# Filler products between the first chunks of a decoder layer, and three subtractions moved from GpSimd to DVE

## What was changed

Two further groups of five "warm" products are put into TensorE's order, one after the last product of chunk 0 and one after the last product of chunk 1. The lower halves of w_v for chunks 1 to 3 are made by DVE, with the same subtraction, and GpSimd makes none. For chunks 2 and 3 the split of x now comes before the split of w_v in the list. The waits follow.

```diff
-WARM = 10
+WARM = (10, 5, 5)
...
-    do(("warm",), ("x_split", 0), ("wv_split", 0), ("w_split", 0), at(M0, "v", 0, parts=4)[0:1])
+    do(("warm", 0), ("x_split", 0), ("wv_split", 0), ("w_split", 0), at(M0, "v", 0, parts=4)[0:1])
     do(at(M1, "v", 1, parts=4)[0:1], at(S0, "v", 2, parts=4)[0:1], at(S1, "v", 3, parts=4)[0:1])
-    do(at(O0, "k", 0, parts=4)[0:1], at(O1, "q", 0, parts=4)[0:1], ("x_split", 1), ("wv_split", 1), ("w_split", 1))
-    do(at(M1, "v", 1, parts=4)[1:2], ("wv_split", 2), at(S1, "v", 3, parts=4)[1:2], ("x_split", 2))
+    do(at(O0, "k", 0, parts=4)[0:1], at(O1, "q", 0, parts=4)[0:1], ("warm", 1), ("x_split", 1), ("wv_split", 1), ("w_split", 1))
+    do(at(M1, "v", 1, parts=4)[1:2], ("x_split", 2), at(S1, "v", 3, parts=4)[1:2], ("wv_split", 2))
     do(at(M0, "v", 0, parts=4)[1:2], at(O0, "k", 0, parts=4)[1:2], at(S0, "v", 2, parts=4)[1:2])
-    do(at(O1, "q", 0, parts=4)[1:2], at(M0, "v", 0, parts=4)[2:3], ("w_split", 2), ("wv_split", 3), ("x_split", 3))
+    do(at(O1, "q", 0, parts=4)[1:2], ("warm", 2), at(M0, "v", 0, parts=4)[2:3], ("w_split", 2), ("x_split", 3), ("wv_split", 3))
...
-            sp.wait_ge(v_first_ready, 1)
-            sp.wait_ge(v_split_ready, KD - 1)
+            sp.wait_ge(v_split_ready, KD)
...
-            for c in range(1, KD):
-
-                pool.wait_ge(hi_ready, halves.after(("wv_split", c)))
-                pool.tensor_tensor(wqkv[1][:, c, 2 * D:], w_raw[:, c, 2 * D:], wqkv[0][:, c, 2 * D:],
-                                   ALU.subtract).then_inc(v_split_ready, 1)
...
-                if kind == "wv_split" and name[1] == 0:
-
-                    lower(wqkv[1][:, 0, 2 * D:], w_raw[:, 0, 2 * D:], wqkv[0][:, 0, 2 * D:], name).then_inc(v_first_ready, 1)
+                if kind == "wv_split":
+                    c = name[1]
+                    lower(wqkv[1][:, c, 2 * D:], w_raw[:, c, 2 * D:], wqkv[0][:, c, 2 * D:], name).then_inc(v_split_ready, 1)
...
-                    for _ in range(WARM):
+                    for _ in range(WARM[name[1]]):
                         pe.matmul(ps[W0][:, 0:P], ones[:], ones[:], start=True, stop=True)
...
-                            if c == 0:
-                                pe.wait_ge(v_first_ready, 1)
-                            else:
-                                pe.wait_ge(v_split_ready, c)
+                            pe.wait_ge(v_split_ready, c + 1)
```

More of the change, by code:

```diff
@@ L335, in decoder_layer @@
     hi_ready, split_ready, v_split_ready = sem("hi_ready"), sem("split_ready"), sem("v_split_ready")
-    v_first_ready = sem("v_first_ready")
     max_ready, inverted, inv_copied = sem("max_ready"), sem("inverted"), sem("inv_copied")
```

## The computation

```python
def _L0_attn_ref(x, w_qkv, w_o):
    b, t, d = x.shape                      # 4, 512, 512
    qkv = (x @ w_qkv).reshape(b, t, 3, H, DH)
    q, k, v = (qkv[:, :, 0], qkv[:, :, 1], qkv[:, :, 2])
    scores = jnp.einsum('bqhd,bkhd->bhqk', q, k) * scale
    scores = jnp.where(causal[None, None], scores, -jnp.inf)
    attn = jax.nn.softmax(scores, axis=-1)
    out = jnp.einsum('bhqk,bkhd->bqhd', attn, v).reshape(b, t, d)
    return out @ w_o
...
x = _layernorm(x + _L0_attn_ref(x, L0_attn_w_qkv, L0_attn_w_o), axis=-1)
x = _layernorm(x + _L0_xattn_ref(x, ctx_1024, ...), axis=-1)
x = _layernorm(x + _L0_ffn_ref(x, ...), axis=-1)
```

## Baseline

| | before |
|---|---|
| three runs, us | 148.6, 148.82, 149.46 |
| profiled execution, us | 149.81 |
| its slowest core and span, us | core 5, 148.0 |
| busy share of that span | PE 91%, DVE 72%, ACT 64%, POOL 5% |
| chain that ended last, by engine | PE 72%, DMA 11%, DVE 7% |

### Profiler output for the unedited kernel

The page is one execution under the profiler, slowest core; times in us unless marked ns, Lnnn a source line. Parts: engine busy times, 40 slices in busy tenths (PEclk is TensorE's granted clock), DMA queues, the critical chain, the costliest instruction groups (busy, mean ns, idle before and its releaser), DMA issues.

```text
span 148.0 us, 2915 instructions; the slowest of 8 cores (143.7 to 148.0 us)
## 1 busy us (share of the span) xinstructions
PE 135.4 (91%) x1050; PEld 99.7 (67%) x1050; DVE 106.9 (72%) x206; ACT 94.6 (64%) x187; POOL 7.4 (5%) x17
## 2 busy tenths in 40 slices
PE   7957999999999999789999999998999999999950
PEld 7735787676865795475596465543777959899840
DVE  0344857095789897999896888669669988856871
ACT  3347622669979579999865785928967535672800
POOL 0004500000000000000000020002000000000021
PEclk9997799999999999999999999999999999999997
DMA  5899979999996004997000000293000000000012
GB/s 147 173 292 339 339 281 340 301 332 361 330 330 219 2 0 126 364 263 283 0 0 4 0 2 4 91 312 166 0 0 0 4 0 0 4 0 0 4 49 93
DMA packets 5053, 20.57 MB, mean 139 GB/s; under 512 B 816, under 2 KB 1072, under 8 KB 3376
## 3 DMA queue, kind: packets, MB, share of 16 engines
q1 hardware_dynamic: 5040, 20.38, 42.7%
HBM read 19.86 MB, written 0.52 MB: 138 GB/s over the span
## 4 chain that ended last, share of the span: by engine, by line
PE 72%; DMA 11%; DVE 7%; issue 3%; ACT 2%; SPq 1%; POOL 1%; POOLq 0%; DVEq 0%; ACTq 0%
PE banks L892 7%; PE banks L815 6%; PE banks L816 6%; DMA w_raw<-w_v 6%; PE banks L817 6%; PE banks L941 5%; DMA down_raw<-down 5%; PE banks L963 5%; PE banks L953 5%; PE banks L879 4%; PE banks L977 4%; PE banks L918 4%; PE banks L902 3%; PE banks L958 2%; PE banks L928 2%
## 5 line engine op out<-in xcount | busy, mean ns | idle before, releaser
L498 ACT ACTIVATE exps<-banks,neg_max 128x512 f32<-128x512 f32 (+1 forms) x32 | 18.3, 582 | 7.0 <-DVE neg_max L669 7.0
L669 DVE TENSOR_REDUCE neg_max<-banks 128x2 f32<-128x1024 f32 (+1 forms) x16 | 14.7, 952 | 7.2 <-PE banks L882 7.2
L892 PE MATMUL banks<-ident,exps 128*128 128x128 f32 x96 | 12.9, 275 | 1.3 <-DVE oT L692 1.3
L892 PEld LDWEIGHTS banks<-ident,exps 128*128 128x128 f32 x96 | 10.7, 140 | 3.5 <-issue 1.9
L815 PE MATMUL banks<-xT_lo,wqkv_hi 128*128 128x512 f32 (+1 forms) x32 | 11.6, 361 | 1.7 <-DVE wqkv_lo L584 1.7
L817 PE MATMUL banks<-xT_hi,wqkv_hi 128*128 128x512 f32 (+1 forms) x32 | 10.8, 337 | 0.0
L816 PE MATMUL banks<-xT_hi,wqkv_lo 128*128 128x512 f32 (+1 forms) x32 | 10.8, 336 | 0.0
L474 ACT ACTIVATE absolute<-down_raw 128x2048 bf16<-128x2048 f32 x4 | 7.7, 1915 | 3.4 <-DMA down_raw<-down 3.3
L584 DVE TENSOR_TENSOR wqkv_lo<-w_raw,wqkv_hi 128x1024 fp32r<-128x1024 f32 (+1 forms) x5 | 5.6, 1117 | 5.8 <-ACT wqkv_hi L462 5.7
L815 PE MATMUL banks<-wqkv_lo,xT_hi 128*128 128x512 f32 x16 | 7.8, 486 | 1.3 <-POOL wqkv_lo L433 1.0
L515 ACT COPY probsT<-banks 128x512 f32<-128x512 f32 x14 | 7.8, 601 | 1.5 <-PE banks L892 1.5
(11 more groups left out here) (137 smaller groups left out, 303.2 us busy)
## 6 DMA issues: line engine op xcount, KB each, us to landing
gate_raw<-gate SPq DMA_DIRECT2D x4, 1024.0 KB, 18.4
up_raw<-up SPq DMA_DIRECT2D x4, 1024.0 KB, 22.0
down_raw<-down SPq DMA_DIRECT2D x4, 1024.0 KB, 8.9
w_raw<-w_qk SPq DMA_DIRECT2D x4, 512.0 KB, 9.7
x_raw<-x_T SPq DMA_DIRECT2D x4, 256.0 KB, 8.4
w_raw<-w_v SPq DMA_DIRECT2D x4, 256.0 KB, 9.0
wo_raw<-w_o SPq DMA_DIRECT2D x1, 1024.0 KB, 6.2
ctx_raw<-ctx_T SPq DMA_DIRECT2D x1, 512.0 KB, 12.7
```

The costliest lines, as they stand in the source:

```text
L498: act.activation(exps[s][:, j, :], src[:, 0:Q if s == 0 else T], ACT.Exp, bias=neg_max[:, g, s, j:j + 1], accum_out=sums_of[:, g, s, j:j + ...
L669: dve.tensor_reduce(neg_max[:, g, s, j - 1:j + 1], every_bank[:, QUAD[j - 1]:QUAD[j] + 1, 0:Q if s == 0 else T], AX_X, ALU.max, negate=Tru ...
L892: ins = pe.transpose(out[:, at:at + P], exps[s][:, j, pos * P:(pos + 1) * P], ident[:])
```

## Measured

The kernel now needs 0.84% more time.

The changed kernel takes 149.81 us (median of 20 runs), the kernel before 148.76 us in 20 runs beside it: ratio 1.0084, 95% interval 1.0057 to 1.0112. It is slower. (The ratios, and the means and counts over many runs further down, leave out executions in which one die, four of the cores, ran at a lower clock, or which took over 1.5% more than the kernel's fastest; so a ratio isn't the quotient of two medians.)

A forecast was written before the change was run, and what follows sets the result against it. TensorE, fed chunk by chunk by ScalarE, DVE and GpSimd, was taken as the bound. About -0.4 us on dipped cores and +1.1 to +1.3 on others, still below the slowest's 147.6, gave 148.5 us, range 147.3 to 149.9.

The forecast's parts named there:

- The clock dips behind TensorE's gaps, and the first group keeps it up: First chunks: low clock slows eight products, costing about 1.6 us; cores 5 and 0 gain 1.6 if the group prevents it.
- The strongest way to slower: First chunks: gap before 10.88 us stays, clock falls on some core, both groups paid, 150.0 us; slower by over 0.5%: 0.23.
- The second group costs 1.1 us on every core: After chunk 1: TensorE has no gap there, so the five fillers add 1.1 us on every core.
- The first group fits the gap, and DVE's earlier half gives nothing more: After chunk 0, core 5: fillers run from about 12.05 to near 13.2 us, where chunk 1 starts anyway; earlier w_v gains nothing.
- The sum: Core spans: about -0.4 us on dipped cores, +1.1 to +1.3 on others, ending at 146.3 to 147.1, below the slowest's 147.6.
- A shift in the first chunks reaches the end one for one: First copy of v to end: spans follow its start almost one for one (20.84 and 145.0 us; 22.65 and 148.0).
- DVE has room for three more subtractions: DVE, first chunks: three w_v subtractions fit; the last w_qk loads still decide when the up weights may come in.

## Review

### Why the prediction was wrong

The forecast was no change to speak of, 148.5 us; measured were 149.81 us against 148.76 us, 0.84% slower. The main cause: the second group of five filler products, after chunk 1, stands where TensorE has no gap, and its time goes into the span of every core. It takes 1.12 us on the chain that ended last (16.48 to 17.60 us on core 5), and with it all eight cores need 4.2 us from the end of chunk 1 to the first product of chunk 3, where the kernel before needs 3.1 us on five cores and about 3.5 on three that wait for data there. Added to a kernel with the subtractions on DVE and no filler behind chunk 0, it raised the time from 148.61 to 149.35 us. Both groups with the subtractions left on GpSimd took 149.75 us against 148.39 us before; the subtractions on DVE without the groups took 148.61 us, 0.35% more than before by the ratio (interval 0.09 to 0.6%). So the fillers bring most of the loss.

Point by point:

- *The clock dips behind TensorE's gaps, and the first group keeps it up.* Right, though not on every core. Before, cores 5 and 0 fell to the lower of the two levels (0.50, 1.2 GHz) from about 13.3 to 16.7 us, after TensorE had stood idle (on core 5 at 9.2 to 10.9 and 12.2 to 13.2 us), and the products of chunk 1 took them 5.5 us instead of 3.9. In the profiled executions every core whose mean granted clock was under 0.9875 had such a dip, and no other core had. By that mark, 44 of 264 core spans in kernels without the first group dipped (the kernel before; the subtractions on DVE with no filler, and with the second group alone), and 12 of 232 with it. In the kernel before, marked cores average 146.4 us and the others 144.8, so a dip costs its core 1.6 us, as forecast.
- *The strongest way to slower: the clock falls all the same on some core and both groups are paid on top, 150.0 us.* This came true in part. In 6 of 18 runs of the changed kernel the slowest core was a marked one, and these took 150.0 us in the mean; but the other 12 took 149.6, so it is not the main cause.
- *The second group costs 1.1 us on every core.* Right, measured 1.12 on the chain, and about 1.0 us net, as some cores waited for data at that place before.
- *The first group fits the gap, and DVE's earlier half gives nothing more.* Right for the sum, but the two parts of the change spend the same gap. The group covers the gap that GpSimd left (0.99 us from chunk 0's end to chunk 1, mean of eight cores); with the subtraction on DVE and no filler that gap is 0.38 us. From chunk 0's end to chunk 1's it is 4.91 us after, and 4.9 us on average on the six cores of before that didn't dip: the first group gives such a core nothing. With the subtractions on DVE and no filler it is 4.3 us, so the group takes back the 0.6 us that the earlier half gave at this place.
- *The sum: -0.4 us on the dipped cores, and the others, at 146.3 to 147.1 us, stay below the slowest, 147.6; so 148.5 us.* This step failed. The spans of the profiled execution came out as forecast or a little better (145.8 to 147.1 us; of the forecast's own figures, core 2's 146.1 and 1.1 make 147.2). But the 0.4 was taken off the median, while the 148.0 us of the slowest core, from which 147.6 comes, was read in an execution of 149.81 us, longer than 18 of the 20 runs beside the change. A run takes about 1.8 us more than the span of its slowest core, in both kernels. So 147.6 us stands for a run of 149.4 us, and a run at the median of before has its slowest core at 147.0 us, where the latest of the ordinary cores now are. The end of a dip was also priced too high: 1.6 us is what it is worth to its core, not to the run. Of 15 runs of the kernel before beside the experiments, the 11 with a marked core took 148.4 us in the mean and the four without 147.6, so about 0.75 us (a rough figure from few runs), as other cores come nearly as late. What ends a run is the latest of eight scattered cores: in 18 runs after the change the slowest averages 147.9 us and all cores 146.4 us, and in those 15 runs of before 146.4 and 145.1 us. The spread did not shrink when dips became rare. In the one execution of after with a trace, the two slowest cores (1 and 5) have no dip and share a wait near 92 us (below); what made late cores in the other runs isn't shown.
- *A shift in the first chunks reaches the end one for one.* Not quite, and the table of before shows it: from the first copy of v to the end it is 124.1 us on core 3 and 125.4 us on core 5. Cores 0, 2 and 5 of before wait for the down weights near 92 us, and each of them is the later of two neighbouring cores: from the first cross-attention product to the end they take 122.9 to 123.2 us, the others 122.0 to 122.2. After the change the chain of core 5 holds the wait; its neighbour, core 4, issued the same transfer 0.37 us earlier in its span, and its chain there is TensorE alone:

```profile
91.33 0.71 DVE up_t L703
...
92.06 7.40 DMA down_raw<-down
...
99.48 0.37 ACT absolute L467
99.85 0.83 issue
```

- *DVE has room for three more subtractions.* Right for their time in the changed kernel, where the last subtraction is still that of w_qk (it ends at 20.4 us on core 5, the last one of w_v at 18.8), but a term was missing. With three more instructions on DVE, one reduction near 48 us starts 0.42 us later, and from the first cross-attention product to the end it is 122.3 to 122.6 us (122.8 on one core) instead of 122.0 to 122.2 us on cores that don't wait for the down weights. Three one-column fills in place of the subtractions did the same, and eight fills at DVE's start took it away again. This term takes back what the move to DVE alone, without fillers, had won: of 0.6 us at the end of chunk 1, 0.2 us was lost before the first cross-attention product, which on five of eight cores waits for DVE's copies of v, and the other 0.4 us in this reduction. That kernel took 148.61 us against 148.39 us.

On a core without a dip the terms make up the change in the profiled executions: nothing from the first group and the earlier half, about 1.0 us from the second group (4.23 - 3.26 us, means of eight cores), 0.4 us from the late reduction, 1.4 us in all; the mean span went from 145.0 us (six cores without a dip) to 146.3 us.

### What to carry to other kernels

Going by this case, fillers that keep the clock up belong only where the engine stands idle in the trace of the kernel that they are put into: look, after every other part of the change, whether the gap is still there. What a rare loss is worth is read over many runs and cores, not in one execution that shows it; a cost paid by every core counts against it in full. And when instructions are added to an engine, look at that engine's waits far behind the place as well.

### What the runs showed of the hardware

- An engine's wait can depend on how many instructions stand ahead: the reduction near 48 us waited 0.66 us with no instruction more and with eleven more (three subtractions and eight fills), and 1.07 us with three more, the same on all cores. The Trainium skill, "Runtime: NRT & Kernel Launch", Instruction fetch mechanics, says that each engine's program is streamed in blocks of 256 instructions and that crossing a block boundary is mostly hidden. A stall that moves with the count agrees with a boundary; 0.42 us on an idle engine isn't hidden. The instruction queue's packets in the traces move in the same way: one of 8 KB starts 1.3 to 1.6 us after the reduction's start with nothing added ahead, 0.6 to 0.9 us after it with three instructions more, and 1.1 us or more before it with eleven, on all cores. That it is a boundary, and why it should cost 0.42 us, no run here shows.
- In eight profiled executions, a transfer of the down weights stood on the chain that ended last on 17 of 64 cores, and each of these had issued it after its neighbour (cores 0 and 1, 2 and 3, and so on), by 0.02 to 1.8 us, counted from each core's own start. The transfer took 6.7 to 7.7 us on these cores and 4.7 to 5.8 us on their neighbours. Being later is not enough: a core 2.5 us behind did not wait, nor did two that were 1.7 and 1.8 us behind and twelve that were 0.06 to 0.41 us behind. The Trainium skill, "HBM Reference", Specifications (TRN2), says that two cores share one memory's bandwidth; the rows agree with that, but no run here took the neighbour's transfer away, so the cause of the longer transfer isn't shown.
- DVE's subtraction for the lower half of x took 1.35 us while GpSimd subtracted (core 5 before, at 14.88 us), and 0.68 us in the changed kernel. The Trainium skill, "SBUF — State Buffer", SBUF: two separate sides, says that a DVE operation with two inputs in SBUF and a GpSimd operation that reads SBUF take turns at a shared pair of ports, each holding it for its whole length; the two durations agree, and GpSimd's subtraction ran from 14.41 to 15.68 us.
